# An expert layer in three 16-bit parts, and products that nobody reads, beside a recurrence of 1,024 steps

### What is the reference?

```python
x = x + ffn(cond(x, c))                 # layer 0: modulated product, then a SwiGLU with FP4-quantised operands
hs = scan(step, (c, c), x @ Wk)         # layer 1: 1,024 steps in order, 2 rows of batch, 256 wide
    # gates = xp_t + h @ Wr ; f, o, g = split(gates) ; sf = sigmoid(f)
    # c = c * sf + (1 - sf) * tanh(g) ;  h = sigmoid(o) * tanh(c)
idx = argmax(hs @ router_w.T + router_b)           # 32 experts
y_e = relu(relu(hs @ w1_e + b1_e) @ w2_e + b2_e)   # 256 -> 64 -> 256 for each expert
x = x + y_idx                                      # x is (2, 1024, 256), float32
```

### Which lines change?

- The weights of the router and of both expert layers are kept as a 16-bit high and a 16-bit low part, cut in the first chunk, one piece of 256 columns behind a step (`split_high` on ScalarE, `split_low` on VectorE). The state's history is kept as both parts, which ScalarE copies in each step (`keep_state`); VectorE cuts the hidden units in eight pieces per chunk (`split_hid`).
- `route`, `first` and `second` then do three 16-bit products (high by high, high by low, low by high) where they did one in float32. Their steps move: `first` to steps 24 to 39 and 41, `second` to step 50, 57 to 63 and 2 to 9 of the next chunk.
- The output of the expert layer leaves PSUM through ScalarE (`cut_y`), and VectorE adds the residual from SBUF.
- `idle` makes products of 128x512 in 16 bits that nobody reads: two in each step of the first chunk that has no background and in the listed steps of the last chunk, and 20 and 8 of them in front of the recurrence.

```diff
-        hid_banks = (mm_a, mm_b, mm_b, turn_a)
+        hid_banks = (mm_a, mm_b, mm_a, mm_b)
...
+        hidden_places = {28: (0, 0), 29: (0, 1), 32: (1, 0), 34: (1, 1), 37: (2, 0), 38: (2, 1), 42: (3, 0), 43: (3, 1)}
+        hid_split_places = {40: (0, 0), 41: (0, 1), 42: (1, 0), 43: (1, 1), 44: (2, 0), 46: (2, 1), 47: (3, 0), 49: (3, 1)}
         tail_banks = (mm_a, mm_b, mm_c, turn_a)
...
             def route(m):
-                pe.wait_ge(h_ready, (m + 1) * STEPS)
-                for k in range(KD):
-                    mm = pe.matmul(turn_a[:, :E], hist[:, m % 2, k], router_s[:, k], start=(k == 0), stop=(k == KD - 1))
+                pe.wait_ge(hist_kept, (m + 1) * STEPS)
+                for a, w in PARTS:
+                    for k in range(KD):
+                        mm = pe.matmul(turn_a[:, :E], hist[:, m % 2, a, k], router_h[:, w, k],
+                                       start=(a + w + k == 0), stop=(a == LOW and k == KD - 1))
                 mm.then_inc(logits_done, 1)
...
                 if j == 0:
                     pe.wait_ge(oht_ready, m + 1)
                 pe.matmul(dst, spread[:, b0:b0 + P], oh_tb[:], start=True, stop=False)
-                for k in range(KD):
-                    mm = pe.matmul(dst, w1_s[:, k, b0:b0 + P], hist[:, m % 2, k], start=False, stop=(k == KD - 1))
+                for a, w in PARTS:
+                    for k in range(KD):
+                        mm = pe.matmul(dst, w1_h[:, w, k, b0:b0 + P], hist[:, m % 2, a, k], start=False,
+                                       stop=(a == LOW and k == KD - 1))
                 if j == GRP - 1:
                     mm.then_inc(hid_done, 1)
             def second(m, q, j):
-                if j == 0:
-                    pe.wait_ge(hid_ready, m * NQ + q + 1)
+                if j % 2 == 0:
+                    pe.wait_ge(hid_split, 2 * (m * NQ + q) + j // 2 + 1)
                 b0 = q * GRP + j
-                mm = pe.matmul(turn_b[:, :D], hid[:, q, j], w2_s[:, b0], start=False, stop=(b0 == NB - 1),
-                               skip_group_check=True)
+                for a, w in PARTS:
+                    mm = pe.matmul(turn_b[:, :D], hid_h[:, a, q, j * P:(j + 1) * P], w2_h[:, w, b0], start=False,
+                                   stop=(b0 == NB - 1 and a == LOW), skip_group_check=True)
                 if b0 == NB - 1:
                     mm.then_inc(y_done, 1)
+            first_places = (0, 1, 11, *range(13, 24), 32, 40, *range(42, 48), 49, *range(51, 57))
...
-                elif s == 33:
+                elif 33 <= s < 37:
+                    first(m, 2, s - 33)
+                elif s in (37, 38, 39, 41):
+                    first(m, 3, (37, 38, 39, 41).index(s))
+                elif s == 48:
                     out_bias(m)
-                elif 34 <= s < 38:
-                    second(m, 0, s - 34)
-                elif m < CH - 2 and s in (38, 39, 41, 48):
-                    first(m, 2, (38, 39, 41, 48).index(s))
-                elif m == CH - 2 and 38 <= s < 42:
-                    first(m, 2, s - 38)
-                elif s in (50, 57, 58):
-                    second(m, 1, (50, 57, 58).index(s))
-                elif m < CH - 2 and 59 <= s < 63:
-                    first(m, 3, s - 59)
-                elif m == CH - 2:
-                    if 42 <= s < 46:
-                        first(m, 3, s - 42, mm_c)
-                    elif s == 59:
-                        second(m, 1, 3)
-                    elif 51 <= s < 55:
-                        second(m, 2, s - 51)
-                    elif 60 <= s:
-                        second(m, 3, s - 60)
+                elif s == 50 or s > 56:
+                    i = 0 if s == 50 else s - 56
+                    second(m, i // GRP, i % GRP)
             def layer_two_rest(m, s):
-                if s == 2:
-                    second(m, 1, 3)
-                elif 3 <= s < 7:
-                    second(m, 2, s - 3)
-                elif 7 <= s < 11:
-                    second(m, 3, s - 7)
+                if 2 <= s < 10:
+                    second(m, 2 + (s - 2) // GRP, (s - 2) % GRP)
+            def layer_two_last(m, s):
+                if s < 41 or s == 41:
+                    layer_two(m, s)
+                elif s == 42:
+                    out_bias(m)
+                elif 44 <= s < 60:
+                    second(m, (s - 44) // GRP, (s - 44) % GRP)
+            def idle(bk, count):
+                for _ in range(count):
+                    pe.matmul(bk[:], wr_h[:, HIGH, 0, :P], wr_h[:, HIGH, 0, :4 * P], start=True, stop=True)
             def background(c, s):
                 n, m = c + 1, c - 1
+                if c == 0 and s not in first_places:
+                    idle(turn_b, 2)
+                elif n == CH and s in first_places:
+                    if s == 0:
+                        pe.wait_ge(xp_ready, 3 * CH)
+                    idle(mm_c, 2)
                 if n < CH:
...
-                        pe.wait_ge(hid_ready, m * NQ + 3)
-                    elif m >= 0 and s == 11:
-                        if m >= 1:
-
-                            pe.wait_ge(hid_ready, m * NQ)
+                        pe.wait_ge(hid_ready, m * NQ + 4)
...
-                    elif s == 38:
+                    elif s == 33:
+                        pe.wait_ge(hid_ready, m * NQ + 1)
+                    elif s == 37:
                         pe.wait_ge(hid_ready, m * NQ + 2)
-                    elif s == 33 and m >= 1:
-                        pe.wait_ge(y_ready, m)
+                    elif s == (48 if n < CH else 42) and m >= 1:
+                        pe.wait_ge(y_cut, m)
                     elif s == 12:
-
                         if n < CH:
                             pe.wait_ge(oq_kept, n + 1)
-                        else:
-                            pe.wait_ge(hid_ready, m * NQ)
-                    layer_two(m, s)
+                        if m == 0:
+                            pe.wait_ge(w_split, len(splits))
+                            pe.wait_ge(scaled, 2)
+                    (layer_two if n < CH else layer_two_last)(m, s)
...
-            for part in range(2):
-                turn_hq(0, part)
+            pe.wait_ge(wr_split, 1)
+            idle(turn_b, 20)
+            turn_hq(0, 0)
+            idle(turn_b, 8)
+            turn_hq(0, 1)
...
-            pe.wait_ge(wr_split, 1)
...
-            pe.wait_ge(y_ready, m)
+            pe.wait_ge(y_cut, m)
...
-                    a = act.activation(hid[:, q, j], (bk or hid_banks[q])[:, j * P:(j + 1) * P], ACT.Relu, bias=b1_s[:, b0:b0 + 1],
-                                       scale=1.0 / H_SCALE)
+                    a = act.activation(hid[:, q, j * P:(j + 1) * P], (bk or hid_banks[q])[:, j * P:(j + 1) * P], ACT.Relu,
+                                       bias=b1_s[:, b0:b0 + 1])
                 if part == 1:
                     a.then_inc(hid_ready, 1)
+            def cut_y(m):
+                act.wait_ge(y_done, m + 1)
+                act.activation(y_r[:], turn_b[:, :D], ACT.Relu, scale=1.0 / (GATE_SCALE * W_SCALE)).then_inc(y_cut, 1)
+            def keep_state(st):
+                act.wait_ge(lo_ready, st + 1)
+                c, s = divmod(st - 1, STEPS)
+                act.activation(hist[:, c % 2, :, :, s::STEPS].rearrange("p a k b -> p (a k) b"),
+                               h16[:, st % 2].rearrange("p a k b -> p (a k) b"), ACT.Copy).then_inc(hist_kept, 1)
+            def split_high(i):
+                src, high, _ = splits[i]
+                if i == 0:
+                    act.wait_ge(in_w1, 16)
+                elif i == 2:
+                    act.wait_ge(in_small, 64)
+                elif i == len(splits) - NB:
+                    act.wait_ge(in_w2, 16)
+                act.activation(high, src, ACT.Copy, scale=W_SCALE).then_inc(w_high, 1)
             def background(c, s):
...
+                    if s in split_places:
+                        split_high(split_places.index(s))
+                    if s == 2:
+                        act.activation(b1_s[:], b1_s[:], ACT.Copy, scale=GATE_SCALE).then_inc(scaled, 1)
+                        act.activation(b2_s[:], b2_s[:], ACT.Copy, scale=GATE_SCALE * W_SCALE).then_inc(scaled, 1)
                 if m >= 0:
...
                         keep_onehot(m)
-                    elif s in (28, 29):
-                        hidden(m, 0, s - 28)
-                    elif s in (32, 34):
-                        hidden(m, 1, s // 2 - 16)
-                    elif m < CH - 2 and s in (49, 51):
-                        hidden(m, 2, s // 2 - 24)
-                    elif m == CH - 2 and s in (43, 44):
-                        hidden(m, 2, s - 43)
-                    elif m == CH - 2 and s in (46, 47):
-                        hidden(m, 3, s - 46, mm_c)
-                    elif m < CH - 2 and s == 63:
-                        hidden(m, 3, 0)
+                    elif s in hidden_places:
```

(118 more changed lines are left out.)

### What did one profiled run look like?

The page is one execution under the profiler, slowest core; times in us unless marked ns, Lnnn a source line. Parts: engine busy times, 40 slices in busy tenths (PEclk is TensorE's granted clock), DMA queues, the critical chain, the costliest instruction groups (busy, mean ns, idle before and its releaser), DMA issues.

```text
span 1805.7 us, 96765 instructions
## 1 busy us (share of the span) xinstructions
PE 1675.4 (93%) x40057; PEld 1389.7 (77%) x40057; DVE 1129.1 (63%) x8425; ACT 805.8 (45%) x5624; POOL 11.5 (1%) x12
## 2 busy tenths in 40 slices
PE   2588799999999999999999999999999999999898
PEld 1467687887878788787878878787888878788776
DVE  8666565656666575666657566665756666575551
ACT  1244444444444445444444444444454444444342
POOL 2000000000000000000000000000000000000000
PEclk6777699999999999999999999999999999999797
DMA  5000000000000000000000000000000000000000
GB/s 192 7 3 9 3 3 10 4 12 4 13 3 4 12 4 13 3 13 3 4 13 3 13 3 13 3 4 12 4 12 4 12 3 4 12 4 3 6 4 7
DMA packets 9560, 20.76 MB, mean 11 GB/s; under 512 B 1536, under 2 KB 7712, under 8 KB 8864
## 3 DMA queue, kind: packets, MB, share of 16 engines
q1 hardware_dynamic: 9120, 14.58, 2.3%
HBM read 12.48 MB, written 2.10 MB: 8 GB/s over the span
## 4 chain that ended last, share of the span: by engine, by line
PE 90%; DVE 5%; ACT 3%; issue 2%; DMA 0%; SPq 0%; DVEq 0%
PE gates L334 58%; PE turn_b L398 8%; PE mm_b L390 4%; PE mm_c L309 3%; PE mm_a L390 2%; PE turn_a L390 2%; PE mm_a L290 2%; PE mm_b L290 2%; DVE h L833 2%; ACT so L612 2%; PE mm_c L290 1%; PE mm_b L388 1%; PE mm_a L323 1%; PE mm_c L323 1%; PE mm_b L323 1%
## 5 line engine op out<-in xcount | busy, mean ns | idle before, releaser
L334 PEld LDWEIGHTS gates<-h,wr_h 128*128 128x128 f16 x36864 | 1014.0, 96 | 317.7 <-DVE h L833 310.4
L334 PE MATMUL gates<-h,wr_h 128*128 128x32 f16 x36864 | 1095.1, 177 | 73.3 <-DVE h L833 55.4
L608 ACT ACTIVATE fold<-gates 128x6 f32<-128x6 f32 x2048 | 285.1, 178 | 773.1 <-PE gates L334 773.0
L824 DVE TENSOR_TENSOR_SCAN cells<-fold 128x10 f32<-128x10 f32 x2048 | 286.0, 179 | 430.1 <-ACT fold L608 423.8
L833 DVE SCALAR_TENSOR_TENSOR h<-so,tc 128x2 f16<-128x2 f32 x2048 | 259.8, 161 | 187.3 <-ACT tc L616 162.1
L616 ACT ACTIVATE tc<-cells 128x2 f32<-128x2 f32 x2048 | 295.7, 195 | 0.0
L612 ACT ACTIVATE so<-gates 128x4 f32<-128x4 f32 x1024 | 177.2, 173 | 126.5 <-PE gates L334 0.2
L398 PE MATMUL turn_b<-w_s,hid 128*128 128x256 f32 x512 | 175.6, 430 | 0.0
L837 DVE COPY fold<-cells 128x4 f32<-128x4 f32 x1024 | 169.4, 165 | 0.0
L840 DVE TENSOR_TENSOR h<-hist,h 128x4 f16<-128x4 f32 x1024 | 166.0, 162 | 3.3 <-issue 3.3
L835 DVE SCALAR_TENSOR_TENSOR hist<-so,tc 128x4 f32<-128x4 f32 x1024 | 163.6, 160 | 0.0
(11 more groups left out here) (144 smaller groups left out, 1008.6 us busy)
## 6 DMA issues: line engine op xcount, KB each, us to landing
w_s<-in_w SPq DMA_DIRECT2D x2, 2048.0 KB, 13.5
xt_s<-in_xt SPq DMA_DIRECT2D x16, 128.0 KB, 2.6
x_s<-in_x SPq DMA_DIRECT2D x16, 128.0 KB, 2.1
out<-y_s SPq DMA_DIRECT2D x16, 128.0 KB, 2.0
wq_s<-in_w_gu SPq DMA_DIRECT2D x3, 384.0 KB, 5.7
wr_s<-in_wr SPq DMA_DIRECT2D x1, 768.0 KB, 7.9
wk_s<-in_wk SPq DMA_DIRECT2D x1, 768.0 KB, 8.9
wq_s<-in_w_down SPq DMA_DIRECT2D x2, 352.0 KB, 8.4
```

Source lines behind the costliest of these rows:

```text
L334: return pe.matmul(sums[:, :, lane * B:(lane + 1) * B], wr_h[:, w, k, g * D + m * P:g * D + (m + 1) * P], h16[:, s % 2, piece, k].unsqueez ...
L608: act.activation(fold[:, m * B:(m + 1) * B].rearrange("p b i q -> p b (i q)")[:, :, 4:7], gates[:, m, col:col + 3 * B].rearrange("p (q b) ...
L824: v.tensor_tensor_scan(cells[:, m * B:(m + 1) * B].rearrange("p b i -> p (b i)"), half[:, :, 0], half[:, :, 1], 0.0, ALU.subtract, ALU.mul ...
```

### What were the times without the change?

| | before |
|---|---|
| time, median of 3 runs | 1806.16 us (1803.54 to 1806.44) |
| profiled execution: its time, its span | 1807.7 us, 1805.7 us |
| granted TensorE clock, mean (1.0 is full speed) | 0.945 |
| the same in 40 equal slices of the span, in tenths | 6777699999999999999999999999999999999797 |
| busy: TensorE, VectorE, ScalarE | 1675.4, 1129.1, 805.8 us |
| VectorE idle ahead of the scan of a step, 1,024 steps | 430.1 us |
| VectorE, 128x256 float32: TENSOR_TENSOR, TENSOR_SCALAR | 0.42 us, 0.29 us each |
| ScalarE: one `hidden` block of 128x128 in the loop | 0.36 us each |

### What was predicted before the run?

The prediction took the recurrence, not TensorE's load, to set the time. Its terms, -18 + 8 - 8 + 2 - 5 - 1 = -22 us, gave 1784 us, with a range of 1768 to 1799 us.

### What happened to the run time?

The kernel now needs 1.8% less time.

The changed kernel takes 1773.2 us (median of 4 runs, 1771.68 to 1773.68) against 1806.3 us, a ratio of 0.9817 with a 95% interval of 0.9802 to 0.9833: 33 us less. The profiled execution's span fell from 1805.7 to 1772.0 us, by 33.7 us.

The account below looks back on a forecast made before the run.

Parts of the forecast that it names:

- a `first` cost 0.08 us too much: Steps with a float32 `first` take 1.69 us against 1.61; 16-bit `first` and `second` both hide: up to -18 us.
- the 0.45 estimated: In a step with a 16-bit `first`, six products of 128 columns and the spread take 0.45 us and hide.
- The price of cutting the hidden units on VectorE: Each of 120 `split_hid` takes 0.29 + 0.42 us or more, with about 0.6 us free per step: +6 to +10 us.
- the strongest way to the other side: Clock drops in every chunk, late VectorE cuts lose 0.1 us on some 500 steps: 1815 us; chance of slower 0.06.
- The idle products in the first and last chunk: They hold the clock in the first chunk and partly in the last, -8 us; sharing last-chunk steps with `second`, +2 us.
- Sharing steps with `second`: In the last chunk, idle products share steps with `second`: +2 us.
- The tail, -5 us: Behind the last step, cheaper products save about 7 us and the extra hop over VectorE and ScalarE takes 2 back.
- In front of the recurrence, -1 us: Before the first step, idle products speed up what follows and delay it by about as much: -1 us.

### Why was the prediction right, and where its terms were off?

The forecast was 1784 us in a range of 1768 to 1799; 1773.2 was measured. The direction and most of the mechanism held; the gain came out half as large again as the sum of 22 us. By stage, forecast and measured: chunks 1 to 14 about -9 and -11.6, the first and the last chunk about -7 and -9.3, the tail -5 and -10.8, the start -1 and -2.0. That chunks 1 to 14 came out so close is luck: the sum held a price of 8 us, for cutting the hidden units, that did not exist, and left out a loss of about 5 us to the clock.

**The main cause is the expert layer's 16-bit products.** With them, and none of the products that nobody reads, the kernel took 1780.35 us, 26 to 27 us less than before; with the idle products alone, in float32, 1794.85 us, 12 us less. Both together give 33, mostly since both mend the last chunk. No run has float32 products in the new order of steps, so the order's own share is not shown. In the middle chunks it is likely small, for there every step with a `first` took 1.69 us in float32 and 1.62 in 16 bits, wherever it stood.

**A step is bound by its way around the engines, and a `first` cost 0.08 us too much: right.** A step takes 1.62 us of which the recurrent products are 1.08; background hides in the rest, and a float32 `first` stuck out. Steps with a `first` went from 1.69 to 1.62 us, the time of a step with nearly no background. The spread and six products took 0.55 us, more than the 0.45 estimated, and hid all the same. For the 13 chunks from 2 to 14 the gain is about 13 x 16 x 0.072 = 15 us; measured was 10.0. Nearly all of the missing 5 us are the clock, two points on.

**The price of cutting the hidden units on VectorE, 6 to 10 us: wrong.** The step that failed was that the two instructions of a cut, 0.29 + 0.42 us, do not fit into a room of about 0.6 us. The durations were right and the room was read too small. Timeline of VectorE in such a step of the changed kernel (start us, us, instruction):

```profile
984.34 0.16 DVE L890 TENSOR_TENSOR h<-h 128x4 f16<-128x4 f32 x1
984.42 0.29 DVE L926 CAST hid_h<-hid 128x256 f16<-128x256 f32 x1
984.74 0.43 DVE L928 TENSOR_TENSOR hid_h<-hid,hid_h 128x256 f16<-128x256 f32 x1
985.11 0.28 DVE L875 TENSOR_TENSOR_SCAN cells<-fold 128x10 f32<-128x10 f32 x2
```

The cut begins 0.08 us before the instruction ahead of it ends, and the scan begins 0.06 us before the cut ends: the ends of VectorE's instructions overlap with the next start, and the room from start to start is 0.69 us. The cut does not push the scan back: from the start of `h<-h` (the last instruction ahead of the cut) to the scan pass 0.77 us here, and 0.77 us in the median of steps without a cut, of which about 0.6, the forecast's figure, show as idle. The steps with a cut take 1.62 to 1.63 us, also where a copy of gate inputs (`xp_o`) stands ahead of the cut.

**That shorter products let the clock fall, named as the strongest way to the other side: it happened, at a small price.** In eight of the 13 chunks from 2 to 14 the clock dropped around step 12, behind eight steps that carry only a short `second`. Four more idle products in steps 10 to 12 of each chunk held it, and took the 13 chunks from 1353.9 to 1349.1 us. So the loss was 4.8 us, behind one stretch of such a chunk and not in 500 steps. The sum of that rival does not come out either: 0.1 us on 500 steps are 50 us, which makes 1834 us of the forecast and not 1815.

**The idle products in the first and last chunk, -8 and +2 us: right in the first, wrong in the last.** The first chunk went from 107.8 to 103.5 us, and 4.1 us of that are theirs (107.6 us without them). The last went from 107.9 to 102.9, but there they were nearly without effect (103.3 us without them): what mended it was that 16-bit products at the low clock hide or nearly so (steps with a `first` of 1.71 us, in float32 2.33). On top of the 16-bit products the idle ones bring 5.0 us net in chunks 0, 1 and 15, not 6. Sharing steps with `second` costs 0.9 us in the last chunk, not 2: eleven steps of 1.66 us and one of 2.06, where the expert layer's bias shares the step.

**The tail, -5 us: mis-sized, the largest error.** Measured was -10.8. The forecast priced shorter products (-7) and extra hops over VectorE and ScalarE (+2), and left out how long the low clock lasts. With the clock held up by nine idle products in the routing gap, the float32 tail took 26.4 us instead of 33.5; with it held, the 16-bit tail took 20.5 instead of 22.7. So 5.9 us are the shorter work with the extra hops over VectorE and ScalarE in it, close to what was forecast, and 4.9 us are the clock: the float32 tail lost 7.1 us to it, the 16-bit tail 2.2. The length of `first` in the chain of waits shows when the clock rose, before (float32) and then after (16 bits):

```profile
1775.80 1.19 PE turn_b L380 x2
...
1787.81 3.41 PE turn_b L398 x8
1791.22 0.21 PE mm_c L388
1791.44 0.82 PE mm_c L390 x4
1792.26 0.16 PE mm_c L388
1792.42 0.64 PE mm_c L390 x4
...
1753.12 1.19 PE turn_b L400 x2
...
1758.27 0.59 PE mm_b L411 x6
1758.91 0.34 PE mm_b L411 x6
```

From the first product behind the routing (`turn_b`, the bias) the low clock lasted 16 us before, until about 1791.6 us, and under 6 us after, until about 1758.8 us.

**In front of the recurrence, -1 us: -2.0 measured.** The 28 idle products stand ahead of the last transpositions, which begin 1.0 us later than before but run at the full clock, so that `down` (a product of layer 0) begins only 0.3 us later. Its 12 products take 3.07 us instead of 5.39, for the clock is up by then. The row of before:

```profile
73.44 5.39 PE mm_c L309 x12
```

### What carries over to other kernels?

In a loop that is bound by its latency, work on the busy engine costs only what sticks out of the gap: look for the steps that are longer than a bare one (here 1.69 against 1.62 us), not for the engine's busy time, of which 91 us went for a gain of 33. Where TensorE must wait for other engines before a dense stretch, price that stretch at both clocks and ask how soon it wins the clock back; a handful of idle products in the wait can be worth more than the arithmetic (nine of them took 7.1 us off a float32 tail of 33.5). After making products shorter, look at the granted clock again in the places that had been filled by the longer ones.

### What did the runs show of the hardware?

- The clock fell where no long pause stood. In the first chunk of the kernel before, a step at the low clock takes 1.70 us with 1.15 us of products, so TensorE waits 0.55 us in it, and the granted clock is 0.72 in the mean of the chunk (2.4 GHz is 1.0, 1.2 GHz is 0.5); with the idle products in the steps without background it is 1.00. The Trainium skill, "TensorE: Matmul & The Clock Gate", section "HAM oscillation — how this bites in real kernels", speaks of long idle gaps as what lowers the clock; this trace shows the clock low with short ones in every step. The idle products fill the pauses and are also longer than the 32-column products of a step, so no run separates the pauses from the kind of product.
- How soon a dense stretch won the clock back differed with what it consisted of. Both tails keep TensorE nearly gapless at half clock. In float32 eight `first` (11 us) and then four `second` passed before the clock rose, and with idle products elsewhere in that kernel eight `first` and part of four `second`, 12 us; in 16 bits it rose in the sixth `first`, after 4.5 us.
- A float32 product is not four times a 16-bit one in every shape. At full clock a float32 `second` of 256 columns takes 3.47 / 8 = 0.43 us and a 16-bit product of it 1.31 / 12 = 0.109, four to one; a float32 product of 128 columns takes 0.64 / 2 = 0.32 us and a 16-bit one 0.34 / 6 = 0.057, more than five to one. The Trainium skill, "FP8 and Floating Point Precision", section "TensorE Precision Notes", gives four passes for true float32; the 256-column rows agree, the 128-column ones cost more than that. So three 16-bit products save a quarter of a `second` and almost half of a `first`.
